# Score chunks copied to SBUF with a running minimum, one exponential per tile

## The edit

VectorE copies each score chunk, negated, from PSUM to SBUF. Its accumulator is the minimum over the chunk, seeded with the accumulator of the chunk before it in the tile, so each copy waits for its predecessor. ScalarE then takes one exponential over the tile's 4096 positions in place, in SBUF, with the tile's last accumulator as bias. Score buffers are now released by the copy, and the copy waits for the SBUF tile to be free. The corrections between chunks are gone, GpSimd takes the reciprocal, and the units of the weighted sums stand in other slots. The score chunks of a tile are closed in ScalarE's program at slots 3 and 7, and at slot 0 of the next batch.

```diff
-                    pe.wait_ge(exp_done, n - 1 if at_start else n - 2)
+                    pe.wait_ge(chunk_copied, n - 1 if at_start else n - 2)
...
-                    last = pe.matmul(R[32 * q:32 * q + 32, half, :], wsum[bset][:, j, 2 * half + q // 2, DH * (1 - e):DH * (3 - e)],
+                    last = pe.matmul(R[32 * q:32 * q + 32, half, :], wsum[bset][:, j, DH * (1 - e):DH * (3 - e)],
...
-            UNITS = {6: (1, 2), 11: (3, 5, 6)}
-            LATE_UNITS = {0: (7, 9), 3: (10, 11)}
+            UNITS = {6: (1, 2), 7: (3,), 11: (5, 6, 7)}
+            LATE_UNITS = {0: (9, 10), 3: (11,)}
             HEAD_UNITS = ({5: (0, 1, 2), 6: (3, 4, 5), 7: (6, 7, 8)},
                           {5: (0, 1), 10: (2, 3), 11: (4, 5)},
-                          {5: (0, 1), 6: (2, 3), 7: (4, 5), 9: (6, 8)})
+                          {5: (0, 1), 6: (2, 3), 7: (4, 5), 9: (6, 7, 8)})
...
-            def exp_chunk(i, first, slot, b, bset):
-
-                j, ch = slot // NCHUNK, slot % NCHUNK
-                if ch == 0:
-                    last_use = TILES * i + first + j - (5 if isinstance(b, int) and b > 0 else 6)
-                    if due(last_use + 1):
-                        act.wait_ge(r_tile_done, last_use + 1)
-
-                    if not isinstance(b, int):
-                        act.wait_ge(pool_steps, POOL_STEPS * i + 3 * (b - 3) + j + 1)
-                    elif b == 0 and due(i):
-                        act.wait_ge(pool_steps, POOL_STEPS * i - 2 + j)
-                    elif b == 2 and j == 2 and due(i):
-                        act.wait_ge(pool_steps, POOL_STEPS * i)
-                act.wait_ge(max_ready, SLOTS * i + NCHUNK * first + slot + 1)
-                nc.scalar.activation(E[bset][j][:, ch * CHUNK:(ch + 1) * CHUNK].rearrange("p (h n) -> p h n", h=2),
-                                     S[score_buffer(first, slot)][:, :, :], ACT.Exp, bias=nmax[bset][:, j, ch:ch + 1],
-                                     accum_out=zc[bset][:, j, ch:ch + 1]).then_inc(exp_done, 1)
-
-            def exp_maxima(B, tiles, bset):
-
-                act.wait_ge(dmax_ready, B + 1)
-                nc.scalar.activation(emax[bset][:, 0:tiles, :], dmax[bset][:, 0:tiles, :], ACT.Exp).then_inc(emax_ready, 1)
+            def exp_tile(n, j, bset):
+
+                act.wait_ge(chunk_copied, NCHUNK * (n + 1))
+                nc.scalar.activation(E[bset][j][:, :], E[bset][j][:, :], ACT.Exp, bias=chunk_min[bset][:, j, NCHUNK - 1:NCHUNK], scale=-1.0,
+                                     accum_out=zsum[bset][:, j:j + 1]).then_inc(exp_done, 1)
 
...
-                            if att:
-                                exp_chunk(i, BODY_FIRST + 3 * ROUND * it + 3 * h, slot, b, bset)
                             if att and slot == 0:
-                                exp_maxima(batch_index(i, b) - 1, 3, 1 - bset)
+                                exp_tile(TILES * i + BODY_FIRST + 3 * ROUND * it + 3 * h - 1, 2, 1 - bset)
+                            if att and slot in (3, 7):
+                                exp_tile(TILES * i + BODY_FIRST + 3 * ROUND * it + 3 * h + slot // NCHUNK, slot // NCHUNK, bset)
...
-            def chunk_max(i, first, slot, bset):
-
+            def copy_chunk(i, first, slot, b, bset):
+
+                j, ch = slot // NCHUNK, slot % NCHUNK
+                if ch == 0:
+                    last_use = TILES * i + first + j - (5 if isinstance(b, int) and b > 0 else 6)
+                    if isinstance(b, int) and (b, j) == (2, 2):
+                        last_use = TILES * i - 4
+                    if due(last_use + 1):
+                        dve.wait_ge(r_tile_done, last_use + 1)
+
+                    if not isinstance(b, int):
+                        dve.wait_ge(pool_steps, POOL_STEPS * i + 3 * (b - 3) + j + 1)
+                    elif b == 0 and due(i):
+                        dve.wait_ge(pool_steps, POOL_STEPS * i - 2 + j)
+                    elif b == 2 and j == 2 and due(i):
+                        dve.wait_ge(pool_steps, POOL_STEPS * i)
                 n = SLOTS * i + NCHUNK * first + slot + 1
                 dve.wait_ge(scores_ready, n)
-                dve.tensor_reduce(nmax[bset][:, slot // NCHUNK, slot % NCHUNK:slot % NCHUNK + 1],
-                                  S[score_buffer(first, slot)][:, :, :], AX.XY, ALU.max, negate=True).then_inc(max_ready, 1)
-                return n
-
-            def all_max(done, tiles, bset):
-
-                dve.wait_ge(max_ready, done)
-                dve.tensor_reduce(nall[bset][:, 0:tiles], nmax[bset][:, 0:tiles, :], AX.X, ALU.min).then_inc(nall_ready, 1)
-
-            def max_differences(B, tiles, bset):
-
-                dve.wait_ge(nall_ready, B + 1)
-                dve.tensor_tensor(dmax[bset][:, 0:tiles, :], nall[bset][:, 0:tiles].unsqueeze(2).to_broadcast([P, tiles, NCHUNK]),
-                                  nmax[bset][:, 0:tiles, :], ALU.subtract).then_inc(dmax_ready, 1)
-
-            def weighted_sums(B, tiles, bset):
-
-                dve.wait_ge(emax_ready, B + 1)
-                dve.tensor_tensor(zz[bset][:, 0:tiles, :], zc[bset][:, 0:tiles, :], emax[bset][:, 0:tiles, :], ALU.mult).then_inc(zz_ready, 1)
-
-            def denominators(B, tiles, bset):
-
-                dve.wait_ge(zz_ready, B + 1)
-                dve.tensor_reduce(zsum[bset][:, 0:tiles], zz[bset][:, 0:tiles, :], AX.X, ALU.add).then_inc(zsum_ready, 1)
-                dve.wait_ge(zsum_ready, B + 1)
-                dve.reciprocal(rz[bset][:, 0:tiles], zsum[bset][:, 0:tiles]).then_inc(rz_ready, 1)
+                if ch > 0:
+                    dve.wait_ge(chunk_copied, n - 1)
+                    on_its_own(dve, n - 1)
+                dve.tensor_scalar(E[bset][j][:, ch * CHUNK:(ch + 1) * CHUNK].rearrange("p (h n) -> p h n", h=2),
+                                  S[score_buffer(first, slot)][:, :, :], -1.0, chunk_min[bset][:, j, ch - 1:ch] if ch > 0 else None,
+                                  ALU.mult, ALU.min, accum_out=chunk_min[bset][:, j, ch:ch + 1]).then_inc(chunk_copied, 1)
 
...
-                pool.wait_ge(rz_ready, B + 1)
+                pool.wait_ge(exp_done, first + tiles)
                 if due(first - 3):
                     pool.wait_ge(r_tile_done, first - 3)
-                pool.tensor_tensor(wsum[bset][:, 0:tiles, :, DH:2 * DH],
-                                   emax[bset][:, 0:tiles, :].unsqueeze(3).to_broadcast([P, tiles, NCHUNK, DH]),
-                                   rz[bset][:, 0:tiles].unsqueeze(2).unsqueeze(3).to_broadcast([P, tiles, NCHUNK, DH]),
-                                   ALU.mult).then_inc(wsum_ready, 1)
+                pool.tensor_tensor(rz[bset][:, 0:tiles], zsum[bset][:, 0:tiles], minus_one[:, 0:tiles], ALU.pow).then_inc(rz_ready, 1)
+                pool.wait_ge(rz_ready, B + 1)
+                on_its_own(pool, B + 1)
+                pool.tensor_copy(wsum[bset][:, 0:tiles, DH:2 * DH],
+                                 rz[bset][:, 0:tiles].unsqueeze(2).to_broadcast([P, tiles, DH])).then_inc(wsum_ready, 1)
 
...
-                weight = wsum[bset][:, j, 0:2, DH].unsqueeze(2).unsqueeze(3).to_broadcast([P, 2, 2, ROWS])
                 sums = pool_sum[:, :].rearrange("p (c g r) -> p c g r", c=2, g=2)
                 if j == 0:
-                    pool.wait_ge(wsum_ready, B + 1)
-                pool.tensor_tensor(part, part, weight, ALU.mult).then_inc(pool_scaled, 1)
+                    pool.wait_ge(rz_ready, B + 1)
+                    on_its_own(pool, B + 1)
+                pool.tensor_scalar(part, part, rz[bset][:, j:j + 1], 1.0, ALU.mult, ALU.mult).then_inc(pool_scaled, 1)
```

More of the change, by code:

```diff
@@ L106, in adaln_layer @@
         kT = [sb(f"kT{s}", [P, POS], BF16) for s in range(2)]
-        wsum = [sb(f"wsum{s}", [P, 3, NCHUNK, 3 * DH]) for s in range(2)]
+        wsum = [sb(f"wsum{s}", [P, 3, 3 * DH]) for s in range(2)]
         pool_sum = sb("pool_sum", [P, QUARTER])
@@ L137, in adaln_layer @@
         b1_c = sb("b1_c", [P, NE, NF])
[L139 to L144, removed]
+        chunk_min = [sb(f"chunk_min{s}", [P, 3, NCHUNK]) for s in range(2)]
         zsum = [sb(f"zsum{s}", [P, 3]) for s in range(2)]
         rz = [sb(f"rz{s}", [P, 3]) for s in range(2)]
+        minus_one = sb("minus_one", [P, 3])
         ln = {n: (sb(f"st_{n}", [P, 2, 6]), sb(f"mv_{n}", [P, 2, 2]), sb(f"ve_{n}", [P, 2]), sb(f"rs_{n}", [P, 2]))
@@ L194, in adaln_layer @@
         mod_ready, mod_link, rows_ready = sem("mod_ready"), sem("mod_link"), sem("rows_ready")
-        scores_ready, max_ready, exp_done = sem("scores_ready"), sem("max_ready"), sem("exp_done")
-        nall_ready, dmax_ready, emax_ready, zz_ready = sem("nall_ready"), sem("dmax_ready"), sem("emax_ready"), sem("zz_ready")
-        zsum_ready, rz_ready, wsum_ready = sem("zsum_ready"), sem("rz_ready"), sem("wsum_ready")
+        scores_ready, chunk_copied = sem("scores_ready"), sem("chunk_copied")
```

(35 more changed lines are left out.)

## What the kernel has to compute

```python
scores = jnp.einsum('neax,nebx->neab', Q, K)
A = jax.nn.softmax(scores, axis=2)          # over a, for each b
Out = jnp.einsum('neab,neax->neax', A, V)   # row sums of A, times V
```

## Baseline

| | |
|---|---|
| time, median of 3 | 6566.88 us (6560.57 to 6571.48) |
| profiled execution, span | 6559.5 us |
| TensorE matmul busy | 5856.1 us (89%) |
| TensorE weight load busy | 3178.8 us (48%) |
| VectorE busy | 5891.4 us (90%) |
| ScalarE busy | 5335.8 us (81%) |
| GpSimd busy | 4162.4 us (63%) |
| chain that ended last | PE 49%, issue 18%, DVE 15%, DMA 7%, SPq 5%, ACT 3% |

### Profiler output for the unedited kernel

One profiled execution on the slowest core, in us unless ns is written; L12 is line 12 of the kernel. 1 busy time (PEld: TensorE's weight loads), 2 busy tenths in 40 slices (PEclk: granted clock), 3 DMA queues, 4 the chain that ended last, 5 costly groups with the idle time before them and its releaser, 6 DMA issues.

```text
span 6559.5 us, 136744 instructions
## 1 busy us (share of the span) xinstructions
PE 5856.1 (89%) x44257; PEld 3178.8 (48%) x45016; DVE 5891.4 (90%) x7382; ACT 5335.8 (81%) x10018; POOL 4162.4 (63%) x2637
## 2 busy tenths in 40 slices
PE   4799989999899999999999899998989999899996
PEld 1255444455444554444555444554445544455544
DVE  4999989999899999999999899999999999999993
ACT  3888888888888888888888888888888888888882
POOL 2676666666666766666766666766666666667662
PEclk7999999999999999999999999999999999999999
DMA  4123333133332133332233331333331333322312
GB/s 66 15 61 65 65 59 65 51 68 63 62 62 58 56 73 59 63 62 55 62 66 64 62 61 53 68 65 62 62 62 49 73 60 62 62 58 59 68 46 63
DMA packets 428817, 395.22 MB, mean 60 GB/s; under 512 B 25016, under 2 KB 362560, under 8 KB 428352
## 3 DMA queue, kind: packets, MB, share of 16 engines
q1 hardware_dynamic: 428352, 389.27, 28.3%
HBM read 355.64 MB, written 33.55 MB: 59 GB/s over the span
## 4 chain that ended last, share of the span: by engine, by line
PE 49%; issue 18%; DVE 15%; DMA 7%; SPq 5%; ACT 3%; POOL 2%; DVEq 1%; ACTq 0%; POOLq 0%
PE S L462 16%; PE M L449 12%; PE R L476 10%; PE M L439 10%; DVE nmax L692 9%; DMA w1s<-in_L_ffn_W 5%; SPq L324 4%; ACT E L588 2%; DVE y L806 2%; DVE dmax L704 1%; DMA k_dram<-kparts 1%; PE M L390 1%; POOL wsum L912 0%; POOL kparts L982 0%; SPq L329 0%
## 5 line engine op out<-in xcount | busy, mean ns | idle before, releaser
L692 DVE TENSOR_REDUCE nmax<-S 128x1 f32<-128x1024 f32 x4096 | 4955.2, 1220 | 471.3 <-PE S L462 366.7
L588 ACT ACTIVATE E<-S,nmax 128x1024 f32<-128x1024 f32 x4096 | 4550.4, 1125 | 887.8 <-DVE nmax L692 815.5
L462 PE MATMUL S<-qT,kT 128*128 128x512 bf16 x7433 | 2296.7, 385 | 383.9 <-ACT E L588 191.8
L935 POOL TENSOR_TENSOR pool_sum<-pool_sum,E 128x1024 f32<-128x1024 f32 x768 | 1809.1, 2356 | 129.8 <-POOL E L932 129.8
L476 PE MATMUL R<-E,wsum 128*32 128x256 f32 x26624 | 1762.4, 388 | 64.9 <-POOL wsum L912 64.7
L932 POOL TENSOR_TENSOR E<-E,wsum 128x1024 f32<-128x1024 f32 x768 | 1456.9, 1897 | 20.0
L462 PEld LDWEIGHTS S<-qT,kT 128*128 128x128 bf16 (+1 forms) x8192 | 630.4, 98 | 1429.7 <-issue 668.4
L476 PEld LDWEIGHTS R<-E,wsum 128*32 128x32 f32 x26624 | 720.6, 110 | 1031.5 <-issue 606.5
L912 POOL TENSOR_TENSOR wsum<-emax,rz 128x192 f32<-128x192 f32 (+1 forms) x352 | 174.7, 496 | 1639.8 <-DVE rz L717 1639.8
L439 PE MATMUL M<-h2T,w1s 128*128 128x256 f32 x4096 | 1101.1, 393 | 100.2 <-DMA w1s<-in_L_ffn_W 79.1
L449 PE MATMUL M<-w2s,hid 128*128 128x256 f32 x4096 | 1048.1, 379 | 8.2 <-ACT hid L640 8.2
(11 more groups left out here) (114 smaller groups left out, 2093.4 us busy)
## 6 DMA issues: line engine op xcount, KB each, us to landing
w1s<-in_L_ffn_W SPq DMA_DIRECT2D x256, 512.0 KB, 3.5
w2s<-in_L_ffn_W SPq DMA_DIRECT2D x256, 512.0 KB, 3.7
qT<-q_dram SPq DMA_DIRECT2D x256, 128.0 KB, 9.3
kT<-k_dram SPq DMA_DIRECT2D x256, 128.0 KB, 10.0
q_dram<-qparts SPq DMA_DIRECT2D x32, 384.0 KB, 2.6
k_dram<-kparts SPq DMA_DIRECT2D x32, 384.0 KB, 2.6
xin<-in_L_attn_X_embed SPq DMA_DIRECT2D x33, 256.0 KB, 12.3
x<-in_L_attn_X_embed SPq DMA_DIRECT2D x32, 256.0 KB, 4.0
```

Source lines behind the costliest of these rows:

```text
L462: last = pe.matmul(S[score_buffer(first, slot)][:, h, :], kT[parity][:, tile_cols(tile)], qT[parity][:, q0:q0 + 512], start=True, stop=True)
L588: nc.scalar.activation(E[bset][j][:, ch * CHUNK:(ch + 1) * CHUNK].rearrange("p (h n) -> p h n", h=2), S[score_buffer(first, slot)][:, :, : ...
L692: dve.tensor_reduce(nmax[bset][:, slot // NCHUNK, slot % NCHUNK:slot % NCHUNK + 1], S[score_buffer(first, slot)][:, :, :], AX.XY, ALU.max, ...
L935: pool.tensor_tensor(sums, sums, part, ALU.add).then_inc(pool_steps, 1)
```

## On the chip

Change in run time: +3.6%.

The changed kernel took 6804.95 us (median of 4, 6800.82 to 6816.93) against 6564.29 us of the kernel before (median of 4, with one run more than in the table above): a ratio of 1.0364, with a 95% interval of 1.0349 to 1.0379. It is slower by 3.6%.

What follows compares the result with a forecast made beforehand. A ring of waits through ScalarE's long exponential was to set each expert batch at 18.1 us, 0.4 us more; eight batches in 32 blocks give about 100 us, the other three batches roughly cancel: 6680 us, range 6460 to 6890.

Steps and rivals of the forecast that it cites:

- a ring through exponential, hidden take, down projection and copies: In each expert batch, a closed chain of waits predicted to take 18.1 us, 0.4 us more than before.
- exponential to down projection: First part of the expert batch's chain of waits: exponential 4.4 us, hidden-unit take 0.86 and latency 0.1.
- the down slots to the last copy: Second part of that chain: four down slots with score chunks, 5.2 us, then last copy with latency, 1.45 us.
- expert sum and four copies: Third part of that chain, on VectorE: expert sum 0.87 us and four copies 5.2 us, together 6.1 us.
- The exponential: ScalarE's 4096-wide exponential, predicted at about 4.4 us with its accumulator read, from 1125 ns for 1024.
- The copy: VectorE's score-chunk copy, predicted to cost about what the scan costs, 1.28 to 1.35 us with its wait for the predecessor.
- a longer copy: A copy slower than predicted: its cost enters the expert batch's chain of waits five times, widening the slow side.
- the other three batches of a block: Batches outside the eight expert batches: removed work, about 5 us, and waits behind long exponentials, 4 to 5 us, roughly cancel.
- the removed steps: Work the change deletes in a block's three batches outside the expert batches, put at about 5 us.
- The strongest way to the faster side: TensorE's own work sets an expert batch at 17.3 us, kernel about 6440 us; faster by over 0.2% given 0.28.
- Its first condition: For the faster outcome of about 6440 us, ScalarE's 4096-wide exponential runs near 3.9 us.
- queues of scores hide the takes: Second condition for about 6440 us: queued score work covers ScalarE's takes, leaving TensorE's own work to set the batch.

## Review

### Why the prediction had the direction and missed the size

The main cause of the loss is the place of the 4096-wide exponentials in ScalarE's in-order program, together with the chained copies that each of them waits for. An exponential takes 3.71 us, and the small takes that TensorE waits for (hidden units, the transposed gate, h1T, K) stood behind it. A take is ScalarE's move of a small result out of PSUM. With those takes moved ahead of the exponentials and nothing else changed, the kernel took 6391.35 us instead of 6804.95 us: the whole loss of 241 us is gone, and the kernel is 2.8% faster than the one before (0.9721 of it). The chain is the other half of it. With the exponentials left where they were, and the copies without the seed and without the wait for the copy before (the running minimum left out), the kernel took 6569.5 us, level with the one before (0.9988 of it). With both edits it took 6405.4 us. So the loss needs both, and undoing either takes it away. The forecast of 6680 us had put the loss at some 115 us; it was 241.

- **Forecast: slower, 6680 us, because of a ring through exponential, hidden take, down projection and copies.** The ring is a closed chain of waits: a batch's first exponential, the hidden take behind it, the down projection, four copies, the expert sum and four more copies, after which the next batch's first exponential can start. The direction and this mechanism were right, for the expert batches. The ring was put at 18.1 us and measured 18.10 us, 0.42 us more than before in the ordinary expert batch (the third to the eighth of a block), where 0.4 had been put. Its terms were not all right: exponential to down projection was put at 5.36 us and took 4.59 us; the down slots to the last copy were put at 6.65 us and took 7.14 us; expert sum and four copies were put at 6.1 us and took 6.38 us. The errors cancelled, so that the sum came out to 0.01 us is luck.
- **The exponential was put at 4.4 us by scaling from the 1024-wide row; it took 3.71 us.** Scaling a row of 1125 ns by four keeps its fixed part four times. The Trainium skill, page "ScalarE: Activation LUTs", section "What ACT_TABLE_LOAD costs", puts an activation with a pointer bias at about 280 ns plus 0.833 ns per element; an estimate from that is 3.69 us for 4096. The trace agrees, with 3.71 us.
- **The copy was put at 1.28 to 1.35 us with its wait; it took 1.44 us** from one to the next of a tile (1283 ns, then a read of the accumulator of 83 ns and the wait for it). Without seed and wait it ran at 1.15 to 1.30 us, the latter where TensorE's score chunks set the pace. The prediction had named a longer copy as what widens the slow side, and this came about. In the expert batches it costs nothing of itself: with the takes ahead, kernels with and without the seed both have batches of 17.28 us. Where the takes stand behind the exponentials, taking seed and wait out shortened the kernel by 235 us. Between the profiled executions it gave 124 us in the ordinary expert batches (18.10 to 17.43 us each), 155 at the starts of the blocks and 29 in the first block, and 66 were lost again in the blocks' second expert batches.
- **"In the other three batches of a block, the removed steps (about 5 us) and the same waits behind long exponentials (h1T, K, gT; some 4 to 5 us) roughly cancel": this is the step that failed.** These batches, called the head of a block here (measured with the first expert batch, up to its expert sum), had been put at no change. They got 126 us longer in 31 blocks, 4.1 us each, more than the 81 us of the ordinary expert batches. The removed steps had been put at 5 us and showed 3.2 us at the start: at VectorE's product for the residual the changed kernel was 3.2 us ahead (19.48 against 22.68 us after the last expert sum). By the copy of the gate it was 1.3 us behind, at the first up projection 2.2 us, at the end of the head 3.3 us in the median. ScalarE's exponentials, each held up by chained copies, stood ahead of h1T, K, V and the gate. TensorE's clock fell as well: in one head it fell about 1.3 us behind a wait of 2.03 us for the gate, and its mean was then 0.53 of full speed over 7 us. The heads spent about 355 us at 1.2 GHz against 109 us before. With the order changed in the expert batches alone, the kernel took 6636.78 us and the heads kept 93 of the 126 us. With the takes ahead in the heads too, the gate was copied 6.9 us sooner (46.05 instead of 52.92 us after the last expert sum), the granted clock in the 7 us around that copy, looked at in one head, was 1.00, and the heads took about 28 us less than in the kernel before. Without the seed and its wait, in the old order, they took about 28 us less too. How much of the heads' loss is the wait itself and how much the clock was not separated. My estimate for the most that the clock can account for: 246 us more at half speed hold work of 123 us at full speed, so up to 123 of the 126 us, if TensorE was working all that time.
- **Not in the sum: the first block and the second expert batch.** The block without expert work took 16 us longer. That is the chained copies: with the takes ahead it was only 5 us shorter again, without seed and wait 29 us. The second expert batch of a block waits for expert weights that are loaded behind the transfers of the next block's queries and keys, and lost 22 us. That wait is 77.4 us in total in the changed kernel and 16.7 us with the takes ahead, where ScalarE's second rounding of queries and keys, which releases those transfers, comes 6.9 us sooner (38.70 instead of 45.58 us). That the rounding causes it is argued from these times, not tested by itself. The kernel without seed and wait fits only if the length of the head is counted too: its rounding comes 2.1 us sooner than in the changed kernel, but its head ends 4.4 us sooner, and the wait for weights grows to 129.8 us. TensorE's clock has a part in these batches as well: their time at half clock is 82 us in the changed kernel and 3 us with the takes ahead.
- **The strongest way to the faster side had been put at 6440 us, if the takes were hidden.** Its first condition, an exponential near 3.9 us, was met (3.71 us); the other, that queues of scores hide the takes, was not. So it did not come about in this kernel, but it describes what the reordered one does: TensorE's work sets a batch at 17.28 us (17.3 had been put), and the time is 6391.35 us.

### What to carry to other kernels

When many short instructions on an in-order engine are merged into one long one, list what other engines wait for behind it: the fewer busy microseconds (here 853 us less on ScalarE) are worth nothing if a take of under 1 us is late by up to 3.7 us. Put the takes that the busiest engine needs ahead of the long instruction, and only then judge the merge; the same change was 3.6% slower in one order and 2.8% faster in the other. Whether the kernel before would also gain from a better order of its takes was not tried; its down projection waited only 8.2 us in total for them. A longer step on a closed ring lengthens every round, the same step off the ring does not: the chained copy made the expert batch 18.10 instead of 17.43 us in one order, and left it at 17.28 us in the other. So test which ring is closed before trimming its parts, and undo each suspect by itself: here two different edits each took the loss away, and either run alone would have looked like the whole cause.

### What the runs showed of the hardware

- A VectorE copy with an accumulator output is two rows, the copy (1220 ns for 1024 elements from PSUM, 1283 ns with a pointer operand) and a read of the accumulator (83 ns). When the next one needs that value, they follow each other in 1.44 us; when not, in 1.15 us at best.
- GpSimd's reciprocal of three numbers per partition as a power of -1 took 846 ns on average, more than VectorE's reciprocal (176 ns in the median). It held TensorE up no longer than before: the wait for the weights that follow was 23.1 us in total, against 64.7. GpSimd's scaling of 1024 elements by a pointer took 1119 ns as tensor-scalar, against 1897 ns as tensor-tensor with a broadcast.
- A 16-element VectorE multiply (the gate) took 1.08 us in 28 of the 32 blocks of the changed kernel and 0.17 us in the other four; in the kernel before and in the one with the takes ahead it took 0.17 us in all 32. In each of the 28 a GpSimd subtraction of SBUF tensors was running: in one, the multiply ran from 3011.75 to 3012.83 and the subtraction of 1.15 us from 3011.64. In the others none was. The Trainium skill, page "SBUF — State Buffer", section "Who interferes with whom", says that a VectorE instruction with two SBUF inputs contends with a GpSimd instruction that reads SBUF; these rows agree.
